# Attention spelled out and its scores interleaved with the last page pairs

**Profiler page.** How to read it: one execution, slowest core, us unless ns; L and a number is a source line. 1 busy time by engine, 2 the same in 40 slices (tenths; PEclk the granted TensorE clock), 3 DMA queues, 4 the chain that set the end, 5 groups by cost and what they waited for, 6 DMA issues and landing times. The chain is left out here.

```text
span 682.4 us, 11448 instructions
## 1 busy us (share of the span) xinstructions
PE 576.7 (85%) x2997; PEld 371.4 (54%) x2997; DVE 463.9 (68%) x1299; ACT 289.0 (42%) x694; POOL 392.6 (58%) x495
## 2 busy tenths in 40 slices
PE   5688888888888999999999967158886888887997
PEld 3366666666666776634354443135553555556775
DVE  5478888888788866172668874524774777773777
ACT  1333333333333342233654643034663666664564
POOL 5466666666667564011114676777775773772770
PEclk9799999999999999999999995587997999996999
DMA  6100000000003997021000171299999999997996
GB/s 188 31 17 16 18 21 17 16 17 16 16 17 154 423 426 309 2 75 49 1 0 32 39 301 50 81 347 404 343 330 374 330 349 312 346 333 254 296 337 207
DMA packets 69192, 117.62 MB, mean 172 GB/s; under 512 B 7952, under 2 KB 58896, under 8 KB 66320
## 3 DMA queue, kind: packets, MB, share of 16 engines
q1 hardware_dynamic: 38112, 68.19, 27.4%
q0 software_dynamic: 10752, 29.37, 12.7%
q10 hardware_dynamic: 20272, 19.41, 8.3%
HBM read 54.03 MB, written 54.53 MB: 159 GB/s over the span
## 5 line engine op out<-in xcount | busy, mean ns | idle before, releaser
L528 POOL DMA_INDIRECT sorted_z<-big,sloti x96 | 95.3, 993 | 37.0 <-issue 29.9
L1069 DVE COPY w_d<-tab 128x387 f32 x144 | 73.0, 549 | 37.2 <-issue 20.6
L1114 PE MATMUL ps<-ident,tab 128*128 128x128 f32 x384 | 59.8, 291 | 32.1 <-DVE tab L827 21.5
L561 POOL DMA_INDIRECT big<-sorted_o,sloti x64 | 60.6, 947 | 32.8 <-issue 18.9
L695 ACT ACTIVATE w_v<-ps,w_d 64x128 f32<-64x128 f32 x144 | 52.2, 363 | 61.0 <-PE ps L1356 56.9
L1114 PEld LDWEIGHTS ps<-ident,tab 128*128 128x128 f32 x384 | 45.0, 147 | 54.3 <-DVE tab L827 31.7
L1114 PE MATMUL ps<-ident,weights 128*128 128x128 f32 x288 | 50.7, 303 | 25.9 <-DMA weights<-sorted_z 25.9
L1345 PE MATMUL ps<-w_d,w_v 64*128 64x256 f32 x288 | 53.1, 447 | 18.6 <-ACT w_v L695 18.6
L447 POOL TENSOR_TENSOR tab<-tab 128x256 f32<-128x256 f32 x32 | 23.3, 727 | 79.1 <-DVE tab L824 79.1
L1145 PE MATMUL ps<-tab 128*128 128x256 f32 x256 | 65.5, 379 | 0.0
L1108 PE MATMUL ps<-weights,big 128*128 128x512 f32 x128 | 62.0, 608 | 0.5 <-ACT big L599 0.5
(11 more groups left out here) (186 smaller groups left out, 1196.5 us busy)
## 6 DMA issues: line engine op xcount, KB each, us to landing
sorted_z<-tab SPq DMA_DIRECT2D x12, 1536.0 KB, 22.3
weights<-sorted_z SPq DMA_DIRECT2D x72, 256.0 KB, 4.7
sorted_o<-weights ACTq DMA_DIRECT2D x72, 256.0 KB
tab<-big SPq DMA_DIRECT2D x32, 256.0 KB
big<-ffn_b SPq DMA_DIRECT2D x1, 4096.0 KB, 14.4
out<-tab SPq DMA_DIRECT2D x32, 128.0 KB
tab<-ffn_w SPq DMA_DIRECT2D x1, 3096.0 KB, 10.0
tab<-ffn_w2a SPq DMA_DIRECT2D x3, 1032.0 KB, 6.3
```

The costliest lines, as they stand in the source:

```text
L528: pool.indirect_dma_start(out=sorted_z[r], out_offset=bass.IndirectOffsetOnAxis(ap=sloti[:, t, r:r + 1], axis=0), in_=z2_all[:, t, :], in_ ...
L561: pool.indirect_dma_start(out=dst, out_offset=None, in_=sorted_o[r], in_offset=bass.IndirectOffsetOnAxis(ap=sloti[:, t, r:r + 1], axis=0)) ...
L1069: dve.tensor_copy(w_d[:, 2 * (s % WS) + h, :].rearrange("p (s m) -> p s m", s=3), tab3[:, :, bass.ds(s // TP * TSEG + leaf[2 * s + h] * SE ...
L1114: m = pe.transpose(dst[:, c * P:(c + 1) * P], src[:, c * step:(c + 1) * step], ident[:, :])
```

**Timings so far.**

| What | Before |
|---|---|
| Median of three runs | 684.22 us |
| Profiled execution | 684.24 us, span 682.4 us |
| Busy: PE, DVE, ACT, POOL | 85%, 68%, 42%, 58% of the span |
| Gathers of values (L561) | 32, 947 ns each; first at 625.86 us; 4.1 us from issue to landing |
| Copies of queries and keys (L351) | 32 of 256 KB |
| Score products near the end (L1108) | at 671.70 and 673.12 us, 0.61 us each |
| Last sum (L1096) | at 679.66 us, 0.48 us |

**Reference program.**

```python
h = embeddings[X]                                     # 32 x 128 x 256
h = h + attn(layernorm(h))                            # a layer trained by one step inside
x = layernorm(h)
for tree in (q, k, v):                                # 16 leaves, 64 hidden units in each
    cur = 0
    for _ in range(4):
        cur = 2 * cur + 1 + (x @ node_w[cur] + node_b[cur] >= 0)
    leaf = cur - 15
    out[tree] = relu(x @ w1[leaf] + b1[leaf]) @ w2[leaf] + b2[leaf]
attn = softmax(einsum('bqd,bkd->bqk', q, k) / 16)
return h + einsum('bqk,bkd->bqd', attn, v)
```

**Change tried.** The copies of queries and keys are gone: TensorE reads them where they were gathered. The attention's step without values (transposes, scores, maximum, exponential, transposed exponentials) is a function `attend(i)` on each engine, called from iteration 66 of the pair loop on, once in each of its last eight iterations, and after the loop for the rest; the product with the values runs eight tiles behind it. Transposed exponentials and outputs are kept for all tiles, in the room of queries and keys. So that the attention has banks of its own, the hidden layer and the output of a pair use one bank of each kind from pair 48 on, and the transposes, scores and exponentials of the attention use one bank each (3, 5 and 7); the products with the values have two (0 and 1). The gathers of keys get the wait that those of values have: four under way. The loop in hardware registers becomes spelled-out instructions.

```diff
-        qk_e, qkt_e = cut(2 * D, U, esc), cut(2 * D, 2, esc)
-        v_all, o_e = scr[:, 0:NT * D].rearrange("p (t d) -> p t d", d=D), cut(D, U, esc)
-        p_e, pt_e = cut(P, U, esc), cut(P, 2, esc)
-        mx_e, nm_e, sum_e, rec_e = cut(1, 4, esc), cut(1, 4, esc), cut(1, 4, esc), cut(1, 4, esc)
+        qkt_e = cut(2 * D, 2, esc)
+        p_e, mx_e, nm_e, rec_e = cut(P, U, esc), cut(1, U, esc), cut(1, U, esc), cut(1, U, esc)
+        sum_e = cut(1, NT, esc)
+        assert at[0] <= 2 * TSEG
+        v_all = scr[:, 0:NT * D].rearrange("p (t d) -> p t d", d=D)
+        pt_all = qk_all[:, 0, :, 0:P]
+        o_all = qk_all[:, 1, :, :]
...
+        E_FIRST = 66
+        E_EARLY = PAIRS + 2 - E_FIRST
+        def hid_bank(s):
+            return 2 + s % 2 if s < 2 * TP else 2
+        def out_bank(s, h):
+            return 4 + 2 * h + s % 2 if s < 2 * TP else 4 + 2 * h
...
-                    if r == 2 and t >= U:
-                        pool.wait_ge(v_gathered[k], 16 * (t // U))
+                    if r > 0 and t >= U:
+                        pool.wait_ge((k_gathered, v_gathered)[r - 1][k], 16 * (t // U))
                     dst = qk_all[:, 1 - r, t, :] if r < 2 else v_all[:, t, :]
-                    done = (q_gathered, k_gathered, v_gathered[k])[r]
+                    done = (q_gathered, k_gathered[k], v_gathered[k])[r]
...
-            def load_qk(t, k):
-                sp.dma_start(qk_e[:, k, :].rearrange("p (s o d) -> p s o d", s=2, o=1),
-                             qk_all[:, :, bass.ds(t, 1), :]).then_inc(qk_ready[k], 16)
...
+            for e in range(NT):
+                sp.wait_ge(out_ready, e + 1)
+                sp.dma_start(out_v[:, e:e + 1, :], o_all[:, e:e + 1, :]).then_inc(out_stored, 16)
+            sp.wait_ge(out_stored, 16 * NT)
...
+            def attend(i):
+                if i < NT:
+                    act.wait_ge(qkt_ps, i + 1)
+                    if i >= 2:
+                        act.wait_ge(att_ps, i - 1)
+                    act.copy(qkt_e[:, i % 2, :], ps[:, 3, :]).then_inc(qkt_ready, 1)
+                e = i - 1
+                if 0 <= e < NT:
+                    act.wait_ge(nm_ready, e + 1)
+                    if e >= U:
+                        act.wait_ge(pt_ps, e - U + 1)
+                    act.activation(p_e[:, e % U, :], ps[:, 5, 0:P], ACT.Exp, bias=nm_e[:, e % U, :],
+                                   scale=ATT_SCALE, accum_out=sum_e[:, e, :]).then_inc(p_ready, 1)
...
+                if t == E_FIRST:
+                    act.wait_ge(wd_ready, 4 * TP)
+                if E_FIRST <= t < PAIRS + 2:
+                    attend(t - E_FIRST)
+            for i in range(E_EARLY, NT + 1):
+                attend(i)
...
+            def attend(i):
+                e = i - 1
+                if 0 <= e < NT:
+                    dve.wait_ge(att_ps, e + 1)
+                    if e >= U:
+                        dve.wait_ge(p_ready, e - U + 1)
+                    dve.tensor_reduce(mx_e[:, e % U, :], ps[:, 5, 0:P], AX.X, ALU.max).then_inc(mx_ready, 1)
+                    dve.wait_ge(mx_ready, e + 1)
+                    dve.tensor_scalar(nm_e[:, e % U, :], mx_e[:, e % U, :], -ATT_SCALE, None, ALU.mult).then_inc(nm_ready, 1)
+                e = i - 2
+                if 0 <= e < NT:
+                    dve.wait_ge(pt_ps, e + 1)
+                    dve.tensor_copy(pt_all[:, e, :], ps[:, 7, 0:P]).then_inc(pt_ready, 1)
...
+                if E_FIRST <= t < PAIRS + 2:
+                    attend(t - E_FIRST)
+            for i in range(E_EARLY, NT + E_EARLY + 2):
+                attend(i)
+                s = i - E_EARLY - 1
+                if 0 <= s < NT:
+                    dve.reciprocal(rec_e[:, s % U, :], sum_e[:, s, :]).then_inc(rec_ready, 1)
+                    dve.wait_ge(rec_ready, s + 1)
+                    dve.wait_ge(pv_ps, s + 1)
+                    dve.scalar_tensor_tensor(out=o_all[:, s, :], in0=ps[:, s % 2, 0:D], scalar=rec_e[:, s % U, :],
+                                             in1=h_all[:, s, :], op0=ALU.mult, op1=ALU.add).then_inc(out_ready, 1)
...
+            def attend(i):
+                if i < NT:
+                    pe.wait_ge(k_gathered[i % U], 16 * (i // U + 1))
+                    if i >= 1:
+                        pe.wait_ge(qkt_ready, i)
+                    for r in (1, 0):
+                        m = turn(ps[:, 3, (1 - r) * D:(2 - r) * D], qk_all[:, r, i, :])
+                    m.then_inc(qkt_ps, 1)
+                e = i - 2
+                if 0 <= e < NT:
+                    pe.wait_ge(p_ready, e + 1)
+                    if e >= 1:
+                        pe.wait_ge(pt_ready, e)
+                    pe.transpose(ps[:, 7, 0:P], p_e[:, e % U, :], ident[:, :]).then_inc(pt_ps, 1)
+                e = i - 1
+                if 0 <= e < NT:
+                    pe.wait_ge(qkt_ready, e + 1)
+                    if e >= 1:
+                        pe.wait_ge(p_ready, e)
+                    product(ps[:, 5, 0:P], lambda c: qkt_e[:, e % 2, c * P:(c + 1) * P],
+                            lambda c: qkt_e[:, e % 2, D + c * P:D + (c + 1) * P]).then_inc(att_ps, 1)
...
+                if t == E_FIRST:
+                    pe.wait_ge(q_gathered, 16 * NT)
+                    pe.wait_ge(hid_ready, 4 * TP)
+                    pe.wait_ge(o_ready, 4 * TP)
...
-                        pe.wait_ge(o_ready, 2 * (s - 1))
+                        pe.wait_ge(o_ready, 2 * (s - 1 if s <= 2 * TP else s))
...
-                        pe.wait_ge(hid_ready, 2 * (s - 1))
+                        pe.wait_ge(hid_ready, 2 * (s - 1 if s <= 2 * TP else s))
...
+                if E_FIRST <= t < PAIRS + 2:
+                    attend(t - E_FIRST)
...
+            for i in range(E_EARLY, NT + E_EARLY + 1):
+                attend(i)
+                s = i - E_EARLY
+                if 0 <= s < NT:
+                    pe.wait_ge(v_gathered[s % U], 16 * (s // U + 1))
+                    pe.wait_ge(pt_ready, s + 1)
+                    if s >= 2:
+                        pe.wait_ge(out_ready, s - 1)
+                    pe.matmul(ps[:, s % 2, 0:D], pt_all[:, s, :], v_all[:, s, :], start=True, stop=True).then_inc(pv_ps, 1)
```

More of the change, by code:

```diff
@@ L290, in tower @@
         o_stored = [sem(f"o_stored{k}") for k in range(U)]
-        q_gathered, k_gathered = sem("q_gathered"), sem("k_gathered")
+        q_gathered = sem("q_gathered")
+        k_gathered = [sem(f"k_gathered{k}") for k in range(U)]
         v_gathered = [sem(f"v_gathered{k}") for k in range(U)]
-        qk_ready = [sem(f"qk_ready{k}") for k in range(U)]
         qkt_ps, qkt_ready, att_ps = sem("qkt_ps"), sem("qkt_ready"), sem("att_ps")
@@ L296, in tower @@
         pt_ready, pv_ps, rec_ready, out_ready = sem("pt_ready"), sem("pv_ps"), sem("rec_ready"), sem("out_ready")
-        out_stored = [sem(f"out_stored{k}") for k in range(U)]
+        out_stored = sem("out_stored")
         WLOADS = 5
@@ L680, in store @@
                               o_d[:, 2 * j:2 * j + 2, :]).then_inc(o_stored[j], 16)
+            def attend(i):
[11 more added lines that the diff above has]
+                                   scale=ATT_SCALE, accum_out=sum_e[:, e, :]).then_inc(p_ready, 1)
+            act.activation(exp_dry[:, :], newcols[:, 0:1], ACT.Exp)
             for t in range(PAIRS + LAG):
@@ L694, in _ @@
                         half = slice(h * HID, (h + 1) * HID)
-                        act.activation(ht_d[half, s % 4, :], ps[half, 2 + s % 2, 0:P], ACT.Relu,
+                        act.activation(ht_d[half, s % 4, :], ps[half, hid_bank(s), 0:P], ACT.Relu,
                                        bias=w_d[half, 2 * (s % WS) + h, 2 * HID:2 * HID + 1]).then_inc(hid_ready, 1)
@@ L1053, in _ @@
                         if r < 2:
-                            dve.tensor_tensor(o_d[:, 2 * j + h, :], ps[:, 4 + 2 * h + s % 2, 0:D],
+                            dve.tensor_tensor(o_d[:, 2 * j + h, :], ps[:, out_bank(s, h), 0:D],
                                               b2_01[:, bass.ds(r * NLEAF * D + n * D, D)], ALU.add).then_inc(o_ready, 1)
@@ L1057, in _ @@
                             dve.tensor_tensor(o_d[:, 2 * j + h, :].rearrange("p (e n) -> p e n", e=2),
-                                              ps[:, 4 + 2 * h + s % 2, 0:D].rearrange("p (e n) -> p e n", e=2),
+                                              ps[:, out_bank(s, h), 0:D].rearrange("p (e n) -> p e n", e=2),
                                               b2_2[:, :, bass.ds(n * SEG, P)], ALU.add).then_inc(o_ready, 1)
@@ L1070, in _ @@
                                         tab3[:, :, bass.ds(s // TP * TSEG + leaf[2 * s + h] * SEG, SEG)]).then_inc(wd_ready, 1)
[L1073 to L1098, removed]
@@ L1100, in _ @@
-            pipelined(dve, NT, e_body, lag=4, first=2)
+                if E_FIRST <= t < PAIRS + 2:
[9 more added lines that the diff above has]
```

(16 more changed lines are left out.)

**Estimate beforehand.** A longer pair loop and one score bank's whole circle bound it: first values at 638 us, 23 tiles about 45, start 1, end 9, span about 693, perhaps 2 less; 691, so time 692.5; predicted 692 us, range 682 to 700.

**Effect.** Change in run time: +1.2%.

| What | Before | After |
|---|---|---|
| Median time | 684.24 us (10 runs) | 692.26 us (10 runs, 691.05 to 694.13) |
| Ratio to before | | 1.012 (95% interval 1.0099 to 1.014) |
| Profiled execution | 684.24 us, span 682.4 us | 695.16 us, span 693.4 us |
| Busy: PE, DVE, ACT, POOL | 85%, 68%, 42%, 58% | 84%, 67%, 42%, 57% |
| Last output of the pair loop | 619.81 us | 630.07 us |

The kernel became slower by 1.2%. The copies of queries and keys are gone (the page of the profile has 59.80 MB on the first hardware queue, 68.19 before), and every stage behind pair 48 is later than it was.

What follows compares the result with a forecast made beforehand.

Steps and rivals of the forecast that it cites:

- The step that named the bank as the cause: Attention behind the loop: with one score bank each tile waits for the whole circle, 1.95 us against 1.42.
- The size of the circle: Attention tile, maximum to next maximum: 0.50, 0.58, about 0.22, 0.61 and 0.04 us, together 1.95 us.
- The longer loop: Pair loop: some five interleaved iterations at 3.5 us instead of 2.14, about 6 us; single banks maybe 2 more.
- The late values: Behind the loop: first product with values moves from 630.6 to about 638 us; TensorE idles there for several microseconds.
- The last figure: Attention from 638 us: 23 tiles about 45 us, start 1, end 9; span about 693, perhaps 2 less by overlap.
- The strongest way to the other side: Attention: circle hides, tiles at 1.42 us, loop grows by 4 us only: about 680 us; faster by over 0.5% 0.20.

**Why the prediction was right, and in which steps it was not.**

It was 692 us, slower, with the range 682 to 700; measured were 692.26 us against 684.24, a ratio of 1.012 (1.0099 to 1.014).

**The main cause.** With the attention's step without values spelled out as it is, each tile behind the pair loop goes through one closed circle of TensorE, VectorE, ScalarE and TensorE: 1.845 us a tile, whatever else TensorE has to do. Two things each close it: TensorE's program puts the transpose of the last tile's exponentials ahead of the next tile's scores, and the scores have one bank. The kernel before had neither: it transposed a tile's exponentials one tile later and had two banks. With the attention wholly behind the loop and the loop as before, the kernel was 1.9% slower than before (696.16 us) although the copies of queries and keys were gone; with the transpose one tile later and two banks for the transposes, the scores and the transposed exponentials, the same kernel took 681.61 us, 0.3% faster than before. Those 14.5 us are the circle, but for about 1.3 us by the traces: the slower kernel's first three steps (2.40, 2.39 and 2.08 us) fell where its granted clock was 0.51, from 620 to 630 us, and the faster one's was 1.00 there. With the interleaving kept, the same edits took the change from 692.26 to 687.42 us: of the 8 us that the change lost the circle is 4.8, and the other 3 lie in the longer loop and the wait for the values, which went when the interleaving was undone as well.

**The step that named the bank as the cause failed.** The prediction said that a tile waits for the whole circle because the scores have one bank. It did not see that the change also moved the transpose one tile nearer to its exponential. With two score banks and nothing else the step stayed at 1.845 us (693.95 us): the order alone holds it. With the later transpose and one bank it was 1.835 us (694.17 us): the bank alone holds it too. Only both edits together moved it, to 1.67 us (689.24 us, a time that its interval does not tell apart from the change's), and the rest was the same pattern once more, a single bank for the transposed exponentials whose copy stands behind the maximum in VectorE's order. The page 'PSUM — Partial Sum Buffer' of the Trainium skill, in its section 'Summary: rules for kernel authors', says to target a different bank where PSUM is read while a matmul runs. Its row does not speak of the pace; here the second bank was needed for that too (with the later transpose 1.835 us a tile with one score bank and 1.67 with two), and was not enough when the program order made the same wait (1.845 us with two).

**The size of the circle was nearly right.** It was summed to 1.95 us from rows of the last tile of before; 1.845 us was measured. The exponential reaches its transpose 0.51 us after its start and not 0.58, and the scores follow the transpose by 0.17 us and not 0.22.

**The longer loop was nearly right as a whole, with its parts mis-sized.** Six microseconds were forecast for the interleaving and two for single banks. In the trace of the change the seven steps with interleaving took 18.9 us instead of 14.98, so 3.9 us, since an iteration took 2.4 to 3.1 us and not 3.5. With single banks, 16 pairs took 36.4 to 37.8 us where 34.26 was the time before, so 2.1 to 3.6 us. Together, from output 48 to the last, the six traces with both took 55.3 to 56.7 us where 49.24 was the time before: 6.0 to 7.5 us longer, and 8 were forecast. The time of the last output itself spreads more (4.8 to 11.4 us later than before), because single executions differ ahead of that stretch, where output 47 came at 567.05 to 573.79 us (568.43 before). The timed runs with single banks from pair 64 on (691.44 us) could not tell the part of the banks.

**The late values were right in kind, and their time was met by luck.** The first product with values was forecast near 638 us and came at 638.33 in the profiled execution, with TensorE idle for 4.50 us before it and its granted clock at 0.79 and 0.87 in the two stretches of 10 us around it. Two errors cancel in that figure. The forecast carried over the 9 us between the last bias add and this product from the kernel before; but there the product stood behind TensorE's other work (its row shows no idle time, and it came 4.75 us behind the first gather), while in the change it came 2.80 us behind the gather and 7.4 us behind the bias add. And in this execution the loop ended 10.3 us later, where 8 were forecast. With these products twelve tiles behind instead of eight the wait was gone, and the trace was 3.2 us shorter from the first gather to the end; the timed runs (690.38 us) did not resolve it.

**The last figure was right in part by luck.** From the first product with values to the end the sum had 55 us, from 638 to 693, and then took 2 us off for overlap. The trace has 55.1 us, so the overlap did not show. The spans of the change's other runs have a median of 690.4 us, 3.0 below the profiled one; by that the product stood near 635 us in a usual run (an estimate from these two numbers), some 3 us earlier than forecast. The two errors cancel to within a microsecond.

**What the interleaving was worth.** It takes eight tiles out of the part behind the loop and pays in the loop. With the circle in place it wins, 692.26 against 696.16 us; with the circle gone it loses, 687.42 against 681.61 us, where a tile behind the loop costs 1.1 to 1.7 us only, while in the traces the loop takes 55.3 us from output 48 to the last with the interleaving and 49.25 without, and TensorE waits 4.46 us for the first values with it. That a tile without a product with values can run at 1.1 us was not in the prediction.

**The strongest way to the other side did not happen.** It needed tiles at 1.42 us and a loop longer by 4 us, for 680 us. The tiles took 1.845 us, and the loop grew by 6.0 to 7.5 us. Both count: with two banks of each kind and the later transpose (1.56 us a tile) the kernel took 687.42 us, and 681.61 us when its loop did not grow at all, without the interleaving.

What stays open: why the executions differ by several microseconds ahead of output 47, and how many of the microseconds of single banks reach the end in the timed runs.

**What to carry to other kernels.**

When stages of a pipeline are written out by hand, follow one item around: wherever stage B of the last item stands ahead of stage A of the next one in an engine's program, that order is a wait as hard as a shared buffer, and a second buffer changes nothing until the order leaves a whole item between them. A pipeline that is written anew should be compared with the old one in its order as well as in its buffers: here the old one had the whole item, and the new one lost it unnoticed. Sum the circle (here 0.51 + 0.51 + 0.17 + 0.66 us) and compare it with the busiest engine's work per item; the larger of the two was the step here. Work that is moved under another loop pays only if an item costs more where it was than it lengthens that loop, so settle the pipeline's step first.

**What the runs showed of the hardware that was not expected.**

A small TensorE operation inside a waiting circle can be nearly free: the transpose that waits between exponential and scores made the distance from exponential to scores longer by 0.07 us (0.68 against 0.61 with the transpose one tile later) and the time from scores to maximum shorter by 0.06 us (0.66 against 0.72). Counting the 0.33 us of its row as a gain of moving it was wrong by nearly all of it: the step went from 1.845 to 1.835 us. The weight load for the scores began 0.59 us behind the exponential's start with the waiting transpose ahead of it and 0.57 us without; why it began no earlier is not shown.
